# Layer 0's own rows read straight from SBUF, and two accumulator banks for layer 1

## The edit

The copy into own_ps and its bank go. The own rows get two SBUF buffers, filled by turns, and `product0` reads them there. The free bank becomes a second accumulator for layer 1, chunks using the two by turns, so `sums1` waits for the evacuation of the chunk before the last.

```diff
-        own = sb("own", [P0, CHUNK])
+        own = [sb(f"own{i}", [P0, CHUNK]) for i in range(2)]
...
-        own_ps = pb("own_ps", [P0, CHUNK])
-        acc1 = pb("acc1", [128, CHUNK])
+        acc1 = [pb(f"acc1_{i}", [128, CHUNK]) for i in range(2)]
...
             def load_own(q):
-                if q >= 1:
-                    sp.wait_ge(own_in_psum, q)
-                if q == 1:
-                    sp.wait_ge(z0_made, (EXPANDED + 1) // PAIR)
+                if q >= 2:
+                    sp.wait_ge(z0_made, PAIRS * (q - 1))
...
-                    sp.dma_start(own[SPT * first:SPT * end, :], src).then_inc(own_here, 16)
+                    sp.dma_start(own[q % 2][SPT * first:SPT * end, :], src).then_inc(own_here[q % 2], 16)
...
-                dve.wait_ge(own_in_psum, q + 1)
+                dve.wait_ge(own_here[q % 2], 16 * len(ROWS0) * (q // 2 + 1))
...
                 nc.vector.tensor_tensor(
                     z0[:, a * CHUNK:b * CHUNK].rearrange("p (t n) -> p t n", n=CHUNK),
-                    own_ps[:, None, :].to_broadcast([P0, b - a, CHUNK]),
+                    own[q % 2][:, None, :].to_broadcast([P0, b - a, CHUNK]),
                     shifted[0:P0, a * CHUNK:b * CHUNK].rearrange("p (t n) -> p t n", n=CHUNK),
                     ALU.mult).then_inc(z0_made, 1)
...
-            def own_to_psum(q):
-
-                act.wait_ge(own_here, 16 * len(ROWS0) * (q + 1))
-                if q >= 1:
-                    act.wait_ge(z0_made, PAIRS * q)
-                nc.scalar.copy(own_ps[:, :], own[:, :]).then_inc(own_in_psum, 1)
...
-                if s == 0 and q >= 1:
-                    pe.wait_ge(prev1_made[1], q)
-                    if q <= 2:
-                        pe.wait_ge(direct1_out, q)
+                if s == 0 and q >= 2:
+                    pe.wait_ge(prev1_made[1], q - 1)
+                    if q <= 3:
+                        pe.wait_ge(direct1_out, q - 1)
...
-                    nc.tensor.matmul(acc1[:, :], w1_hi[:, of], z1_hi[:, slot, at], start=first, stop=False)
+                    nc.tensor.matmul(acc1[q % 2][:, :], w1_hi[:, of], z1_hi[:, slot, at], start=first, stop=False)
```

More of the change, by code:

```diff
@@ L120, in cin_kernel @@
         expanded = prev0 + prev1
-        y_most = own_ps[0:1, 0:B - CB]
-        y_last = acc1[0:1, 0:CB]
+        y_most = acc1[0][0:1, 0:B - CB]
+        y_last = acc1[1][0:1, 0:CB]
         acc2_last = acc0[:, 0:HALF]
@@ L133, in cin_kernel @@
         w1_lo_made = sem("w1_lo_made")
-        own_here = sem("own_here")
-        own_in_psum = sem("own_in_psum")
+        own_here = [sem(f"own{i}_here") for i in range(2)]
         shifted_here = [sem(f"shifted_here{k}") for k in range(PAIRS)]
@@ L313, in product0 @@
                     if k == 0:
-                        dve.wait_ge(own_here, 16 * len(ROWS0))
+                        dve.wait_ge(own_here[0], 16 * len(ROWS0))
                     for t in range(a, b):
                         dve.wait_ge(expanded_made, t + 1)
-                        last = nc.vector.tensor_tensor(z0[:, t * CHUNK:(t + 1) * CHUNK], own[:, :],
+                        last = nc.vector.tensor_tensor(z0[:, t * CHUNK:(t + 1) * CHUNK], own[0][:, :],
                                                        expanded[t % len(expanded)][0:P0, :], ALU.mult)
@@ L559, in side_a1 @@
                     act.wait_ge(z2_made, PIECES * (q - 1) + 3)
-                side_a(1, acc1, prev1, prev1_made)
+                side_a(1, acc1[q % 2], prev1, prev1_made)
             def direct1(q):
                 act.wait_ge(feat01_done, q + 1)
-                direct(1, acc1, direct1_out)
+                direct(1, acc1[q % 2], direct1_out)
             def side_b1(q, quadrant):
@@ L568, in side_b1 @@
                     act.wait_ge(z2_made, PIECES * q)
-                side_b(1, acc1, prev1, prev1_made, quadrant)
+                side_b(1, acc1[q % 2], prev1, prev1_made, quadrant)
             def evacuate2(q):
@@ L607, in turn @@
                 hi(c + 1, 8)
-                if c + 3 < CHUNKS:
-                    own_to_psum(c + 3)
                 if c + 2 < CHUNKS:
@@ L625, in _ @@
             act.dma_start(wl_sb[0:H, 3:6], wl[H:O, :]).then_inc(small_here, 16)
-            own_to_psum(0)
             load_weights(act, w1_raw, w1, O, w1_here[0][0], 0, 0)
@@ L633, in _ @@
             nc.scalar.copy(w1_hi[:, :], w1_raw[:, :]).then_inc(w1_hi_made, 1)
-            own_to_psum(1)
             high_part(8)
@@ L640, in _ @@
             direct1(0)
-            own_to_psum(2)
             side_a0(1)
@@ L690, in sums1 @@
                         at, of, first = tile(t)
-                        last = nc.tensor.matmul(acc1[:, :], w1_raw[:, of], z1[:, slot, at], start=first,
+                        last = nc.tensor.matmul(acc1[q % 2][:, :], w1_raw[:, of], z1[:, slot, at], start=first,
                                                 stop=done and t == SPLIT - 1)
@@ L699, in sums1 @@
                     at, of, first = tile(t)
-                    nc.tensor.matmul(acc1[:, :], w1_hi[:, of], z1_hi[:, slot, at], start=first, stop=False)
-                    nc.tensor.matmul(acc1[:, :], w1_lo[:, of], z1_hi[:, slot, at], start=False, stop=False)
+                    nc.tensor.matmul(acc1[q % 2][:, :], w1_hi[:, of], z1_hi[:, slot, at], start=first, stop=False)
+                    nc.tensor.matmul(acc1[q % 2][:, :], w1_lo[:, of], z1_hi[:, slot, at], start=False, stop=False)
                 pe.wait_ge(z1_lo_made, parted(n))
@@ L704, in sums1 @@
                     at, of, first = tile(t)
-                    last = nc.tensor.matmul(acc1[:, :], w1_hi[:, of], z1_lo[:, slot, at], start=False,
+                    last = nc.tensor.matmul(acc1[q % 2][:, :], w1_hi[:, of], z1_lo[:, slot, at], start=False,
                                             stop=done and t == SPLIT - 1)
@@ L748, in expand @@
                 if t == 0:
-                    pe.wait_ge(own_here, 16 * len(ROWS0))
+                    pe.wait_ge(own_here[0], 16 * len(ROWS0))
                     pe.wait_ge(pick_made, 3)
@@ L753, in expand @@
                 at = SPT * SPT * t
-                nc.tensor.matmul(expanded[t % len(expanded)][0:P0, :], pick[:, at:at + P0], own[:, :],
+                nc.tensor.matmul(expanded[t % len(expanded)][0:P0, :], pick[:, at:at + P0], own[0][:, :],
                                  start=True, stop=True).then_inc(expanded_made, 1)
@@ L767, in _ @@
             for _ in range(WARM_UPS_LATER):
-                nc.tensor.matmul(acc1[:, :], w0_sb[:, 0:O], w0_sb[:, 0:CHUNK], start=True, stop=True)
+                nc.tensor.matmul(acc1[0][:, :], w0_sb[:, 0:O], w0_sb[:, 0:CHUNK], start=True, stop=True)
             for s in range(SPLITS):
```

## The program it belongs to

```python
prev = x                                   # (512, 40, 16) float32
for w, b in ((w0, b0), (w1, b1), (w2, b2)):
    h, o = prev.shape[1], w.shape[0]       # o = 128
    out = einsum('bhd,bmd,ohm->bod', prev, x, w.reshape(o, h, 40)) + b
    out = relu(out)
    prev = out[:, :64]
    direct.append(out[:, 64:])
y = concatenate(direct, 1).sum(-1) @ wl.T  # (512, 1)
```

## Baseline

| what | value |
|---|---|
| time, median of 3 runs | 488.46 us (488.19 to 488.98) |
| the profiled execution | 489.11 us, its span 487.3 us |
| TensorE (PE) busy | 478.1 us, 98% of the span |
| VectorE (DVE) busy | 443.5 us, 91% |
| ScalarE (ACT) busy | 318.1 us, 65% |
| GpSimd (POOL) busy | 354.9 us, 73% |
| HBM read | 74.51 MB, 153 GB/s |

### One profiled run, no edit

One profiled execution on the slowest core, in us unless ns is written; L12 is line 12 of the kernel. 1 busy time (PEld: TensorE's weight loads), 2 busy tenths in 40 slices (PEclk: granted clock), 3 DMA queues, 4 the chain that ended last, 5 costly groups with the idle time before them and its releaser, 6 DMA issues.

```text
span 487.3 us, 6761 instructions
## 1 busy us (share of the span) xinstructions
PE 478.1 (98%) x2472; PEld 312.5 (64%) x2472; DVE 443.5 (91%) x333; ACT 318.1 (65%) x406; POOL 354.9 (73%) x155
## 2 busy tenths in 40 slices
PE   8999996999999999999999999999999999999998
PEld 3444564666776766677676667766666776667765
DVE  3687998999999999999999999999999999997777
ACT  1347386685966768596675959667595866759331
POOL 1070597988879698887969878796987879698710
DMA  7999963556535363653546465354555536041000
GB/s 213 260 248 237 235 213 111 162 188 189 189 115 203 103 214 124 189 189 111 190 117 192 147 189 186 102 200 123 160 178 184 181 99 192 1 140 77 0 1 0
DMA packets 23552, 74.95 MB, mean 154 GB/s; under 512 B 4191, under 2 KB 5456, under 8 KB 21472
## 3 DMA queue, kind: packets, MB, share of 16 engines
q1 hardware_dynamic: 22688, 74.13, 51.1%
q10 hardware_dynamic: 832, 0.40, 0.4%
HBM read 74.51 MB, written 0.00 MB: 153 GB/s over the span
## 4 chain that ended last, share of the span: by engine, by line
PE 78%; DMA 8%; DVE 4%; SPq 3%; issue 3%; ACT 2%; POOL 1%; DVEq 0%; ACTq 0%; POOLq 0%
PE acc L727 25%; PE acc L664 15%; PE acc L700 13%; PE acc L705 12%; PE acc L701 12%; DMA fields<-xf 5%; DVE z L334 4%; DMA w_raw<-w 2%; SPq L213 1%; POOL z_lo L481 1%; ACT prev L523 1%; SPq L256 1%; PE acc L691 1%; SPq L260 0%; ACT w_hi L633 0%
## 5 line engine op out<-in xcount | busy, mean ns | idle before, releaser
L481 POOL TENSOR_TENSOR z_lo<-z,z_hi 128x1024 fp32r<-128x1024 f32 x147 | 348.0, 2391 | 84.8 <-ACT z_hi L505 84.5
L334 DVE TENSOR_TENSOR z<-prev,fields 128x1024 f32<-128x1024 f32 (+2 forms) x224 | 365.5, 1672 | 31.4 <-ACT prev L517 16.5
L505 ACT CAST z_hi<-z 128x1024 fp32r<-128x1024 f32 x147 | 154.0, 1049 | 77.2 <-PE acc L705 38.3
L727 PE MATMUL acc<-z,w_sb 128*64 128x256 f32 x1280 | 141.7, 381 | 0.0
L700 PE MATMUL acc<-z_hi,w_hi 128*128 128x512 f32 x294 | 123.9, 421 | 3.1 <-ACT prev L523 3.1
L727 PEld LDWEIGHTS acc<-z,w_sb 128*64 128x64 f32 x1280 | 90.6, 137 | 49.9 <-issue 6.1
L701 PE MATMUL acc<-z_hi,w_lo 128*128 128x512 f32 x294 | 114.8, 390 | 0.0
L664 PE MATMUL acc<-z,w_sb 120*128 120x512 f32 x224 | 99.1, 592 | 0.0
L705 PE MATMUL acc<-z_lo,w_hi 128*128 128x512 f32 x294 | 91.2, 392 | 2.4 <-POOL z_lo L481 2.4
L523 ACT ACTIVATE prev<-acc,bias_sb 32x512 f32<-32x512 f32 x128 | 82.5, 644 | 2.5
L664 PEld LDWEIGHTS acc<-z,w_sb 120*128 120x128 f32 x224 | 42.5, 190 | 47.7 <-issue 46.0
(11 more groups left out here) (36 smaller groups left out, 62.1 us busy)
## 6 DMA issues: line engine op xcount, KB each, us to landing
shifted<-xs SPq DMA_DIRECT2D x45, 384.0 KB
fields<-xf SPq DMA_DIRECT2D x32, 512.0 KB, 5.4
fields<-xf SPq DMA_DIRECT2D x16, 1024.0 KB, 5.2
fields<-xf SPq DMA_DIRECT2D x32, 256.0 KB, 6.3
shifted<-xs SPq DMA_DIRECT2D x45, 96.0 KB
own<-xs SPq DMA_DIRECT2D x16, 192.0 KB
shifted<-xs SPq DMA_DIRECT2D x15, 192.0 KB
own<-xs SPq DMA_DIRECT2D x16, 48.0 KB
```

The costliest lines, as they stand in the source:

```text
L334: return nc.vector.tensor_tensor(z.rearrange("p (t n) -> p t n", n=CHUNK), prev[:, None, :].to_broadcast([128, b - a, CHUNK]), slot[:, at ...
L481: nc.gpsimd.tensor_tensor(z1_lo[:, slot, :], z1[:, slot, :], z1_hi[:, slot, :].bitcast(fp32), ALU.subtract).then_inc(z1_lo_made, 1)
L505: nc.scalar.copy(z1_hi[:, n % RING1, :], z1[:, n % RING1, :]).then_inc(z1_hi_made, 1)
L727: last = nc.tensor.matmul(acc[H * h:H * (h + 1), :], w2_sb[:, j * H:(j + 1) * H], z2[:, at:at + HALF], start=g == 0 and t == a, stop=g == ...
```

## Forecast, written ahead of the run

TensorE was taken to set the time from 110 us; 2.8 us a turn for 14 chunks (39 us), some 2 us for chunk 1, less 3 for the bank, gave 488.5 + 38 = 526 us, between 486 and 550.

## On the chip

The kernel now needs 8.5% more time.

The change makes the kernel slower: 531.5 us (530.83 to 532.03, 6 runs) against 488.7 us (six runs of the kernel before), a ratio of 1.0855 with a 95% interval of 1.0828 to 1.0883.

What follows compares the result with a forecast made beforehand.

Steps and rivals of the forecast that it cites:

- TensorE paces the steady turns, and a delay on VectorE is free up to 1.22 us a turn: Steady turns from 110 us: TensorE busy throughout the 28.60 us, VectorE for 27.38 us, leaving 1.22 us for VectorE delays.
- Each of the four products of a turn arrives at any moment of a z_lo and waits about 1.0 us: Layer-0 products, steady turns: 0.83 x 1.20 = 1.0 us wait each, 4.0 us for four, 2.8 us a turn beyond VectorE's room.
- Two engines that fall into step give less: Layer-0 products against z_lo: if VectorE and GpSimd fall into step, waits are below the summed estimate; no size given.
- a wait that falls on a z_lo's start gives more: Layer-0 products against z_lo: waits that fall on a z_lo's start exceed the summed estimate; no size given.
- The start costs 2 us, two turns more 5.6 us, and the second bank gives 3 back: Start: chunk 1 adds some 2 us, chunks from 2 on 2.8 us a turn, the second bank takes 3 us away.
- The copy that goes is 0.59 us of ScalarE a chunk, off the path: ScalarE's copy of the own rows into a bank: removing it saves 0.59 us a chunk, off the path.
- 3.1 us is all that the second bank can return: Layer 1 ahead of chunks 1 and 2: second bank removes two TensorE waits, 3.1 us, if the products come in time.
- The other side, 485.5 us if the engines read side by side: VectorE and GpSimd read without waiting, TensorE hides all, only the removed bank wait shows: 485.5 us; faster given 0.17.

## Looking back

### Why the prediction was right, and which terms missed

The main cause, shown: moving the own rows from a bank to SBUF gives the layer-0 product of VectorE two SBUF inputs, and such a product and GpSimd's subtraction z_lo, which reads SBUF too, do not run at once: the one that comes second waits for the end of the other. With the own operand in a bank and all the rest of the change in place the kernel took 488.8 us; with two SBUF inputs but a GpSimd that only writes it took 488.1 us; with both it takes 531.5 us. The products of 120x1024 grew from 1213 to 2559 ns, 60.6 us in all, of which VectorE's idle time took up 16.1 us. That it is GpSimd's reading, and not the kind of its instruction, rests on the one run with memsets and was tried in no other way.

The Trainium skill, "SBUF — State Buffer", section "Who interferes with whom", says that a VectorE instruction with two SBUF inputs contends with a GpSimd one that reads SBUF and not with one that only writes it, and that the second to come blocks. The traces agree: 2559 ns beside the subtraction, at most 1219 ns beside memsets, and a product that ends 1.09 us behind the end of the z_lo it met, where it takes 1.21 us alone.

Point by point:

- *TensorE paces the steady turns, and a delay on VectorE is free up to 1.22 us a turn.* Right. With only one product in four reading two SBUF operands, each about 1.0 us longer, the kernel took 489.9 us against 489.7 us for the kernel before; the steady turn stayed at its 28.64 us, with VectorE busy for 28.52 us of one. Once the delay is over the room, VectorE paces the turn, for 31.34 of 31.51 us in the kernel after.
- *Each of the four products of a turn arrives at any moment of a z_lo and waits about 1.0 us, 4.0 us together, 2.8 us more than the room.* The sum was right: VectorE's busy time in a turn went from 27.38 to 31.34 us, 3.96 more, and the turn from 28.64 to 31.51 us, 2.9 more. The split was not, so the closeness of the sum is in part luck. The products stand at fixed places of the turn: in the steady turns the first takes 2.43 us, the second 3.39, the third 1.6 to 2.2, all against 1.21 beside nothing that it waits for. The fourth does not wait at all (675 ns), since GpSimd is waiting for a cast at that moment. With one bank for layer 1 the same four waits came to 5.5 us in a turn of 32.87 us, and the sum of the prediction would have been the same 4.0.
- *Two engines that fall into step give less.* Wrong. The second product follows the first directly and meets each time a z_lo that has just started, and so pays 2.18 us, the longest wait of the turn. That is the other case that was named, a wait that falls on a z_lo's start gives more, and it comes each turn because the two are in step.
- *The start costs 2 us, two turns more 5.6 us, and the second bank gives 3 back.* The last of these is the term that missed, and it is most of the 5.5 us between 526 and 531.5. The kernel after has lost 8.0 us when the first full group of 80 layer-2 matmuls begins (107.08 against 99.05 us), where the sum had 2 + 5.6 - 3 = 4.6 us, so that 3.4 us were missing there; the other twelve turns took 34.2 us more, where the sum had 33.6. The 7.6 us of waits were near enough, and the bank's 3 us never arrived. With the second bank, and a bank operand for the products, the profiled execution reaches that point at 99.12 us, no sooner than before, and the gain in time was 0.9 us by the medians and not clear of noise.
- *The copy that goes is 0.59 us of ScalarE a chunk, off the path.* So it was, but it stood ahead of a table load of 1.28 us, which the prediction left out. In both kernels the load stands right ahead of ScalarE's first instruction. Before, that was the copy at the very start (2.89 us), where nobody waited; without the copy it is the first evacuation of acc0 (18.18 us in the kernel after), and TensorE's wait behind it grew from 0.24 to 1.52 us. This and a wait of 0.8 us for a cast, which is new where the bank's wait was, stand against the bank's 3.1 us. The trace shows the load on the path; no run tried it alone.
- *3.1 us is all that the second bank can return.* Wrong beyond the start. That figure was read where TensorE sets the pace. With the own rows in SBUF and one bank the kernel took 549.6 us and with two 531.5 us: there the bank is worth 18 us. The late VectorE makes ScalarE's evacuation late, TensorE waits for it (22.8 us, 14 times) and frees z1's ring slots later, and so z_lo starts 1.3 us later, just ahead of the third product of the turn. That product then takes 3.38 us in place of 2.14, and a turn is longer by 1.4 us. The two halves of the change act on each other: the second one hides part of the first one's harm.
- *The other side, 485.5 us if the engines read side by side.* It did not come. With the contention taken away in two ways the kernel took 488.1 and 488.8 us, against 489.7 us before on the same chip: a gain of 0.9 to 1.5 us, where 3 were forecast.

### What to carry to other kernels

Before an operand of a VectorE product is moved from a bank to SBUF, look whether the other one lies in SBUF and what GpSimd reads at that time: the ScalarE copy of 0.59 us a chunk was no waste here, it bought the two engines their independence. GpSimd's busy share times half of one of its instructions for each product is a first estimate of the waits; take off VectorE's room in the turn. It came out at 4.0 us where 3.96 and, with one bank, 5.5 us were measured, so look at where in the turn each product stands: one that follows another directly pays for nearly a whole instruction. Value a buffer in the state in which the kernel will be: a wait worth 3 us at one pace was worth 18 us at another. And when an engine's first instruction goes, ask what was loaded ahead of it and who will wait for that load now.

### What the runs showed of the hardware that was not expected

- With work queued on both engines they took turns, one instruction each: durations of 2.43, 3.36, 3.40 and 3.37 us in a row, against 1.21 and 2.39 us alone. In that stretch neither of them got in twice.
- The blocked time shows as duration of the blocked instruction, with 0.0 us idle before it and nothing in the list of waits. What shows it here is a mean by form that has doubled (1213 to 2559 ns).
- The same product of 120x1024 with two SBUF inputs took 1215 ns in the mean while GpSimd wrote memsets, and 1213 ns with a bank operand beside a GpSimd that read: a second SBUF input by itself cost nothing that shows.
